# Key weights and first context loaded from ScalarE's queue and turned ahead of x, with half of the first query-key products in the turn banks

### What does this kernel compute?

```python
def _L0_xattn_ref(q, kv, Wq, Wk, Wv, Wo, bo):
    ...
    qh = (q @ Wq).reshape(B, N, NUM_HEADS, HEAD_DIM).transpose(0, 2, 1, 3)
    kh = (kv @ Wk).reshape(B, M, NUM_HEADS, HEAD_DIM).transpose(0, 2, 1, 3)
    vh = (kv @ Wv).reshape(B, M, NUM_HEADS, HEAD_DIM).transpose(0, 2, 1, 3)
    scores = jnp.einsum('bhnd,bhmd->bhnm', qh, kh) * scale
    attn = jax.nn.softmax(scores, axis=-1)
    out = jnp.einsum('bhnm,bhmd->bhnd', attn, vh)
    out = out.transpose(0, 2, 1, 3).reshape(B, N, INNER)
    return out @ Wo + bo
...
x = x + _L0_xattn_ref(_layernorm(x, axis=-1), ctx_512, L0_xattn_Wq, L0_xattn_Wk, L0_xattn_Wv, L0_xattn_Wo, L0_xattn_bo)
x = x + _L0_attn_ref(_layernorm(x, axis=-1), L0_attn_k, L0_attn_v)
x = x + _L0_ffn_ref(_layernorm(x, axis=-1), L0_ffn_router_w, L0_ffn_w1, L0_ffn_b1, L0_ffn_w2, L0_ffn_b2)
```

### What does the change do?

The loads of `wk` and of context 0 are issued by ScalarE instead of the sync engine, and the second half of `wq` moves up there. TensorE transposes `wk` and context 0 before x instead of behind it. Both halves of `wkT` are now copied by ScalarE. Query-key parts 2 and 3 go to the turn banks instead of the first two score banks, and the scores of tiles 0 and 1 no longer wait for four parts. Queries 4 and 6 move behind the scores of tiles 0 and 1, query-keys 4 and 6 behind those of tiles 2 and 3, and their copies follow on ScalarE and VectorE. `context_hi(0)` moves from ahead of the tiles to behind the exponential of tile 1; the router mean on VectorE moves to tile 3 and its transposes on TensorE to tile 4.

```diff
@@ -312,12 +312,10 @@
...
             sp.dma_start(wq_sb[:, :, 0:BANK], wq_v[:, :, 0:BANK]).then_inc(wq_in[0], 16)
-            sp.dma_start(wk_sb[:, :], wk).then_inc(wk_in, 16)
+            sp.dma_start(wq_sb[:, :, BANK:INNER], wq_v[:, :, BANK:INNER]).then_inc(wq_in[1], 16)
             ctx_v = ctx_in.rearrange("b (p c) d -> b p c d", c=KC)
-            sp.dma_start(ctx_in32[:, 0], ctx_v[0]).then_inc(ctx_ld[0], 16)
             sp.dma_start(rw_sb[:, :], router_w).then_inc(rw_in, 16)
             sp.dma_start(b1_sb[:, :], b1.rearrange("e (m p) -> (e m) p", p=P)).then_inc(b1_in, 16)
-            sp.dma_start(wq_sb[:, :, BANK:INNER], wq_v[:, :, BANK:INNER]).then_inc(wq_in[1], 16)
             sp.dma_start(bo_bc[:, :], bo.rearrange("(a d) -> a d", a=1).to_broadcast([P, D])).then_inc(bo_in, 16)
@@ -494,17 +492,19 @@
...
             pe.wait_ge(consts, 1)
+            pe.wait_ge(wk_in, 16)
+            for m in range(MC):
+                mm = pe.transpose(bank(1, 2 + m // 4)[:, (m % 4) * P:(m % 4 + 1) * P], wk_sb[:, m * P:(m + 1) * P], ident[:, :])
+                if m % 4 == 3:
+                    mm.then_inc(wkT_ps, 1)
+            pe.wait_ge(ctx_ld[0], 16)
+            turn_pair(0, [[ctx_in32[:, 0, c] for c in range(4 * half, 4 * half + 4)] for half in range(2)])
             pe.wait_ge(normed, NJ)
...
             mm.then_inc(xT_ps, 1)
-            pe.wait_ge(wk_in, 16)
-            for m in range(MC):
-                mm = pe.transpose(bank(1, 2 + m // 4)[:, (m % 4) * P:(m % 4 + 1) * P], wk_sb[:, m * P:(m + 1) * P], ident[:, :])
-                if m % 4 == 3:
-                    mm.then_inc(wkT_ps, 1)
@@ -528,16 +528,12 @@
...
             queries(2, bank(0, 1))
-            pe.wait_ge(ctx_ld[0], 16)
-            turn_pair(0, [[ctx_in32[:, 0, c] for c in range(4 * half, 4 * half + 4)] for half in range(2)])
             pe.wait_ge(wkT_ok, 2)
...
             pe.wait_ge(q_dve, 1)
-            query_keys(2, (bank(0, 0), bank(0, 1)))
-            pe.wait_ge(wq_in[1], 16)
-            queries(4, bank(1, PV))
+            pe.wait_ge(turn_dve, 2)
+            query_keys(2, (bank(1, TURN0), bank(1, TURN1)))
@@ -549,7 +545,7 @@
...
-                    pe.wait_ge(qk_lo, max(g + 1, 4 if g < 2 else 0))
+                    pe.wait_ge(qk_lo, g + 1)
                 if g >= 2:
@@ -759,18 +755,19 @@
...
                     scores(g)
+                if g == 0:
+                    pe.wait_ge(wq_in[1], 16)
+                    queries(4, bank(1, PV))
+                if g == 1:
+                    queries(6, bank(1, MISC))
                 if g == 2:
+                    pe.wait_ge(q_act, 2)
+                    pe.wait_ge(qk_lo, 4)
+                    query_keys(4, (bank(1, TURN0), bank(1, TURN1)))
+                if g == 3:
                     pe.wait_ge(q_dve, 2)
                     query_keys(6, (bank(1, PV), bank(1, MISC)))
-                    pe.wait_ge(qk_lo, 6)
-                if g == 0:
-                    queries(6, bank(1, MISC))
-                if g == 1:
-                    pe.wait_ge(q_act, 2)
-                    query_keys(4, (bank(1, TURN0), bank(1, TURN1)))
-                if g == 3:
+                if g == 4:
                     pe.wait_ge(qk_lo, 8)
@@ -843,30 +840,31 @@
...
-            qk_banks = [bank(0, 2), bank(0, 3), bank(0, 0), bank(0, 1)] + [bank(1, n) for n in (TURN0, TURN1, PV, MISC)]
+            qk_banks = [bank(0, 2), bank(0, 3)] + [bank(1, n) for n in (TURN0, TURN1, TURN0, TURN1, PV, MISC)]
...
+            act.dma_start(wk_sb[:, :], wk).then_inc(wk_in, 16)
+            act.dma_start(ctx_in32[:, 0], ctx_in.rearrange("b (p c) d -> b p c d", c=KC)[0]).then_inc(ctx_ld[0], 16)
             def copy_turned(u, dst):
...
+            for half in range(2):
+                act.wait_ge(wkT_ps, half + 1)
+                act.copy(wkT[:, 4 * half:4 * half + 4, :], bank(1, 2 + half)).then_inc(wkT_ok, 1)
+            for half in range(2):
+                copy_turned(half, ctxT[:, 0, 0, half * BANK:(half + 1) * BANK])
             act.wait_ge(xT_ps, 1)
             act.copy(xT[:, :, :], bank(0, 2)).then_inc(xT_ok, 1)
-            act.wait_ge(wkT_ps, 1)
-            act.copy(wkT[:, 0:4, :], bank(1, 2)).then_inc(wkT_ok, 1)
             act.wait_ge(q_ps, 1)
             act.copy(qhT[:, 0:2, :], bank(0, 0)).then_inc(q_act, 1)
-            for half in range(2):
-                copy_turned(half, ctxT[:, 0, 0, half * BANK:(half + 1) * BANK])
             for n in range(4):
                 qk_hi_part(n)
-            act.wait_ge(q_ps, 3)
-            act.copy(qhT[:, 4:6, :], bank(1, PV)).then_inc(q_act, 1)
-            context_hi(0)
@@ -907,9 +905,14 @@
...
                                    accum_out=den[:, g:g + 1]).then_inc(exped, 1)
+                if g == 0:
+                    act.wait_ge(q_ps, 3)
+                    act.copy(qhT[:, 4:6, :], bank(1, PV)).then_inc(q_act, 1)
                 if g == 1:
-                    for n in range(4, 8):
-                        qk_hi_part(n)
+                    context_hi(0)
+                if g in (2, 3):
+                    qk_hi_part(2 * g)
+                    qk_hi_part(2 * g + 1)
                 if g < TILES and queued(g):
@@ -1066,20 +1069,12 @@
...
-            dve.wait_ge(wkT_ps, 2)
-            dve.tensor_copy(wkT[:, 4:8, :], bank(1, 3)).then_inc(wkT_ok, 1)
+            for half in range(2):
+                lo_turned(half, lambda w: ctxT[:, w, 0, half * BANK:(half + 1) * BANK])
             dve.wait_ge(q_ps, 2)
             dve.tensor_copy(qhT[:, 2:4, :], bank(0, 1)).then_inc(q_dve, 1)
-            for half in range(2):
-                lo_turned(half, lambda w: ctxT[:, w, 0, half * BANK:(half + 1) * BANK])
             for n in range(4):
                 qk_lo_part(n)
-            dve.wait_ge(rw_in, 16)
-            link(dve.tensor_reduce(rw_mean[:, :], rw_sb[:, :], AX.X, ALU.add))
-            link(dve.tensor_scalar(rw_mean[:, :], rw_mean[:, :], 1.0 / D, None, ALU.mult))
-            dve.tensor_scalar(rw_sb[:, :], rw_sb[:, :], rw_mean[:, 0:1], None, ALU.subtract).then_inc(rw_ok, 1)
@@ -1182,13 +1177,18 @@
...
                     dve.tensor_scalar(shift[:, g:g + 1], nmax[:, g:g + 1], LOG_PSCALE, None, ALU.add).then_inc(maxed, 1)
-                if g == 0:
+                if g == 1:
                     dve.wait_ge(q_ps, 4)
                     dve.tensor_copy(qhT[:, 6:8, :], bank(1, MISC)).then_inc(q_dve, 1)
-                if g in (1, 2):
-                    qk_lo_part(2 * g + 2)
-                    qk_lo_part(2 * g + 3)
+                if g in (2, 3):
+                    qk_lo_part(2 * g)
+                    qk_lo_part(2 * g + 1)
                 if g == 3:
+                    dve.wait_ge(rw_in, 16)
+                    link(dve.tensor_reduce(rw_mean[:, :], rw_sb[:, :], AX.X, ALU.add))
+                    link(dve.tensor_scalar(rw_mean[:, :], rw_mean[:, :], 1.0 / D, None, ALU.mult))
+                    dve.tensor_scalar(rw_sb[:, :], rw_sb[:, :], rw_mean[:, 0:1], None, ALU.subtract).then_inc(rw_ok, 1)
+                if g == 4:
                     dve.wait_ge(small_ps, 1)
```

### Where does the old version spend its time?

One profiled execution on the slowest core, in us unless ns is written; L12 is line 12 of the kernel. 1 busy time (PEld: TensorE's weight loads), 2 busy tenths in 40 slices (PEclk: granted clock), 3 DMA queues, 4 the chain that ended last, 5 costly groups with the idle time before them and its releaser, 6 DMA issues.

```text
span 255.4 us, 4100 instructions
## 1 busy us (share of the span) xinstructions
PE 226.0 (89%) x1583; PEld 143.2 (56%) x1583; DVE 144.2 (56%) x318; ACT 131.4 (51%) x206; POOL 51.1 (20%) x48
## 2 busy tenths in 40 slices
PE   0899679998999985996999899897998899999994
PEld 0865344554454442573545446755776677777752
DVE  2275875867596784454466513542557776666401
ACT  2265796948858483661393346606507285552200
POOL 2008754333606062042032000001000000000000
PEclk9999999999999999798899999999999599999999
DMA  6999479390883459958709924993508126500001
GB/s 195 347 411 424 139 152 226 67 151 15 164 167 70 94 111 190 170 149 162 207 16 163 326 82 167 343 348 132 157 8 279 55 65 239 192 3 3 0 0 41
DMA packets 62698, 39.78 MB, mean 156 GB/s; under 512 B 49100, under 2 KB 59028, under 8 KB 62356
## 3 DMA queue, kind: packets, MB, share of 16 engines
q1 hardware_dynamic: 62680, 39.53, 56.6%
HBM read 27.21 MB, written 0.26 MB: 108 GB/s over the span
## 4 chain that ended last, share of the span: by engine, by line
PE 61%; DVE 16%; ACT 9%; issue 8%; DMA 2%; SPq 2%; POOL 1%; DVEq 0%; ACTq 0%
PE ps L747 11%; PE ps L557 8%; PE ps L595 6%; PE ps L674 5%; PE ps L726 5%; DVE nmax L1183 5%; PE ps L656 4%; PE ps L493 4%; PE ps L755 3%; PE ps L631 3%; ACT region_p L908 2%; PE ps L513 2%; DVE region_q L1026 2%; DVE region_t L1028 2%; ACT region_t L855 2%
## 5 line engine op out<-in xcount | busy, mean ns | idle before, releaser
L908 ACT ACTIVATE region_p<-ps,shift 128x1024 f32<-128x1024 f32 x32 | 35.9, 1121 | 37.2 <-DVE shift L1184 37.2
L557 PE MATMUL ps<-region_x,region_q 128*128 128x512 f16 x192 | 48.3, 389 | 2.5 <-DVE region_q L1026 1.5
L1183 DVE TENSOR_REDUCE nmax<-ps 128x1 f32<-128x1024 f32 x32 | 39.0, 1219 | 20.1 <-PE ps L557 20.1
L595 PE MATMUL ps<-region_t,region_c 128*128 128x512 f16 x192 | 47.5, 387 | 0.0
L474 POOL TENSOR_TENSOR region_v<-region_p,region_v 128x1024 f16<-128x1024 f32 x16 | 34.1, 2129 | 49.3 <-ACT region_v L882 49.0
L557 PEld LDWEIGHTS ps<-region_x,region_q 128*128 128x128 f16 x192 | 18.4, 100 | 26.5 <-issue 3.6
L595 PEld LDWEIGHTS ps<-region_t,region_c 128*128 128x128 f16 x192 | 18.8, 99 | 19.2 <-issue 2.0
L1028 DVE TENSOR_TENSOR region_t<-ps,region_t 128x512 f16<-128x512 f32 x32 | 20.6, 686 | 9.0 <-ACT region_t L855 9.0
L493 PE MATMUL ps<-ident,region_p 128*128 128x128 f32 x128 | 17.5, 279 | 3.0 <-DVE region_t L1028 3.0
L855 ACT CAST region_t<-ps 128x512 f16<-128x512 f32 x32 | 17.1, 588 | 5.0 <-PE ps L493 5.0
L493 PEld LDWEIGHTS ps<-ident,region_p 128*128 128x128 f32 x128 | 14.8, 143 | 8.2 <-issue 5.7
(11 more groups left out here) (148 smaller groups left out, 319.8 us busy)
## 6 DMA issues: line engine op xcount, KB each, us to landing
region<-in_L_ffn_w_dram SPq DMA_DIRECT2D x6, 1024.0 KB, 5.4
region_c<-in_L_ffn_w_dram SPq DMA_DIRECT2D x3, 1024.0 KB, 4.9
region_q<-in_L_ffn_w_dram SPq DMA_DIRECT2D x3, 1024.0 KB, 5.6
ctx_in<-in_ctx_dram SPq DMA_DIRECT2D x4, 512.0 KB, 6.7
region<-in_L_attn_k_dram SPq DMA_DIRECT2D x1, 2048.0 KB, 15.9
region<-in_L_attn_v_dram SPq DMA_DIRECT2D x1, 2048.0 KB, 18.5
ctx_in<-in_L_ffn_w_dram SPq DMA_DIRECT2D x2, 1024.0 KB, 6.6
region_a<-in_L_xattn_Wq_dram SPq DMA_DIRECT2D x2, 512.0 KB, 5.7
```

The lines of the kernel that those rows point to most:

```text
L557: mm = pe.matmul(score_ps(g)[:, half * BANK:(half + 1) * BANK], qt[:, qw, b, 2 * t:2 * t + 2, :], ctxT[:, cw, b % 2, half * BANK:(half + 1 ...
L595: mm = pe.matmul(bank(1, PV), ctx_sb[:, cw, b, c], pT[:, pw, k % 2, c, :], start=(c == 0 and cw + pw == 0), stop=(c == KC - 1 and cw == 1))
L908: act.activation(probs[:, g % NP, :], score_ps(g), ACT.Exp, bias=shift[:, g:g + 1], accum_out=den[:, g:g + 1]).then_inc(exped, 1)
L1183: link(dve.tensor_reduce(nmax[:, g:g + 1], score_ps(g), AX.X, ALU.max, negate=True))
```

### What were the times without the change?

| what | value |
|---|---|
| median of 3 runs | 257.02 us (256.35 to 257.51) |
| the profiled execution's own time | 257.37 us |
| its span in the trace | 255.4 us |
| busy share: PE, DVE, ACT, POOL | 89%, 56%, 51%, 20% |
| granted TensorE clock, mean | 0.973 |

### Did it help?

Slower: a run takes 3.2% more time than it did.

| what | before | after |
|---|---|---|
| median | 257.21 us (4 runs) | 268.8 us (264.5 to 283.62, 4 runs) |
| ratio, 95% interval | 1 | 1.032 (1.028 to 1.037) |
| profiled execution | 257.37 us, span 255.4 | 264.5 us, span 261.5 |
| busy PE, DVE, ACT, POOL | 226.0, 144.2, 131.4, 51.1 us | 226.4, 145.1, 131.9, 51.0 us |

The kernel is slower by 3.2%, about 8.3 us. Two of its four executions (271.33 and 283.62 us) and the profiled one of the kernel in the last row of the table of experiments were disturbed (a lower clock in the mean, and a longer time); ratios leave such executions out, and of that profile only the first 40 us are read.

What follows compares the result with a forecast made beforehand. The first tiles were taken as a relay of TensorE, VectorE and ScalarE, with GpSimd freeing buffers; tile 2's transposes 7.1 us late, less 1.3 regained, gave +5.8 and 262.8 us, range 259.3 to 265.5.

Steps and rivals of the forecast that it cites:

- The x transposes wait for the context's load and transposes: At the start: query products wait for a 512 KB load and eight transposes, starting near 11.2 us instead of 9.71.
- The price of loads that come in side by side: At the start: half a microsecond, added to 1.04 us of context transposes in the query products' delay.
- GpSimd's unchanged queue: Context subtraction to tile 0's subtraction: 8.9 us, starting near 25.9, ending near 34.8; tile 3's exponential waits for it.
- From tile 3's exponential to the transposes of tile 2: Exponential 1.3, parts 1.0, low part 0.6, mean 0.9, small transposes 0.5: tile 2's transposes at 39.1 us instead of 31.98.
- old gaps: Gaps up to 40 us and later, claimed to regain 1.3 of the 7.1 us delay, leaving +5.8.
- The way to a faster kernel: GpSimd wait hidden behind tile 3's scores, tile 0's earlier start survives: 255 us; faster by over 0.5% given 0.06.

Runs made afterwards that it cites:

- the kernel in the last row of the table of experiments: Kernel after with context 0's cast ahead of the tiles, router mean at tile 2, high halves of query-key parts 6 and 7 before tile 3's exponential: 257.84 us, ratio 1.000.

### Why the kernel is slower, and why the prediction was right in direction and too small in size

**The main cause.** The kernel is 3.2% slower, about 8.3 us, because the exponential of tile 3 became the point on which the first tiles hang, in two ways of about the same price. It starts late: it reuses tile 0's probability buffer, which GpSimd frees with tile 0's low half, and does so only behind the context's low half, the residual, the masks and the slot numbers, and with the cast of context 0 moved behind tile 1's exponential that queue began at 25.10 us instead of 19.85. ScalarE waited 5.94 us for it. And what TensorE needs next was put behind it: the last query-key parts (6 and 7) and the router mean, for which TensorE's small transposes (of the router weights and the bias b1) wait. These stand ahead of tile 2's transposes in TensorE's program, whose input was ready at 27 us. TensorE stood idle for 9.73 us, and when it went on at 39.57 us it ran until shortly before 44 us at half the full clock (granted 0.50). With the cast alone put back ahead of the tiles, the slowdown fell from 3.2% to 1.4%. With the cast back and the router mean at tile 2 it was 1.8%, the same within the noise, and with the high halves of parts 6 and 7 on ScalarE also ahead of tile 3's exponential it was 0.0% (-0.4 to +0.4). In the kernel before, the late cast alone costs 2.2%. The new start alone (`wk` and context 0 loaded from ScalarE's queue and turned ahead of x) costs nothing (0.0%, -0.4 to +0.5). How much of the second half is the router mean's was not separated by time: the parts were not moved with the mean left in place.

**The ledger at the recips** (the spread of the reciprocals of tiles 0 to 3, TensorE's last wait of this stretch, at 38.80 us before and 47.10 after), from the two profiles: tile 0 starts 1.73 us earlier; from tile 0's to tile 3's exponential +4.19 us (14.10 against 9.91); from there to the recips +5.84 us (13.08 against 7.24). Sum +8.30 us.

**Steps of the prediction, one by one.**

- *The x transposes wait for the context's load and transposes; query products start near 11.2 instead of 9.71; tile 0's exponential comes about 1 us earlier.* In kind right, a little too dark: 10.66 us, and tile 0's exponential 1.73 us earlier. The price of loads that come in side by side was put at half a microsecond; x itself came 1.63 us later (VectorE's first work on it at 5.51 us instead of 3.88; 5.11 to 5.86 in every profile with the new start). That hardly showed, since TensorE held the x transposes for the context until 8.93 us, and x was ready for them at 8.60.
- *GpSimd's unchanged queue takes 8.9 us from the start of the context's low half to the end of tile 0's, starts behind tile 1's exponential and holds tile 3's until 34.8 us.* Right: it took 8.8 us (25.10 to 33.9, where the exponential that waited for it could start), and tile 3's exponential started at 34.02. With GpSimd's order alone changed (residual, masks and slot numbers ahead of the context's low half, the cast left late), the stretch from tile 0's to tile 3's exponential was 10.35 us instead of 14.10, as with the cast moved (10.34).
- *From tile 3's exponential to the transposes of tile 2: exponential 1.3, parts 1.0, low part 0.6, router mean 0.9, small transposes 0.5, in all 4.3 us.* The chain was right, and took 6.13 us (34.02 to 40.15); one term was mis-sized: the router mean was put at 0.9 us and took 2.5 (36.95 to 39.47). Its last instruction, 8x256 elements, took 1.91 us instead of 0.34, and ended at 39.47, when GpSimd's low half of context 1 (37.21 to 39.33) had ended. In all three profiles with the mean at tile 2 instead, with no long GpSimd instruction beside it, this instruction took 0.34 us; in the three with it at tile 3 it took 1.91 or 1.92. The Trainium skill, "SBUF — State Buffer", section "Who interferes with whom", says that a VectorE `tensor_scalar` can enter a mode which shares GpSimd's ports, and that the one that comes second is blocked for the other's whole instruction; the two end times agree with that.
- *Of the 7.1 us by which tile 2's transposes would be late, 1.3 are regained by old gaps up to 40 us and later, so +5.8 us.* This is the step that failed. Tile 2's transposes started at 40.15 instead of 31.98, 8.17 us late, and at the recips the lag was 8.30: nothing was regained. The gap of 9.73 us let the granted clock fall to one half, a cost that the sum did not have; the transposes and the scores behind them took 1.97 and 2.40 us instead of 1.04 and 1.46, 1.9 us more. From the transposes to the recips the kernel after took 6.95 us and the kernel before 6.82. Without those 1.9 us it would have been about 5.1 (an estimate from these rows), so the gaps were there to give back 1.7 us, and the lower clock used them up. No run took the clock's share away by itself. Of the 2.5 us between forecast and ledger, 1.1 had come about by the transposes, with the mis-sized router mean as the largest term (+1.6), and 1.4 behind them.
- *The way to a faster kernel, tile 0's head start surviving at 255 us,* would have needed the wait for GpSimd hidden. With that wait taken away by the early cast the kernel was still slower (1.4%), so this was not enough; the order behind tile 3's exponential also stood against it.

**What happened to the 8.3 us later.** In the profiled execution the span grew by 6.1 us only. The lag was 8.4 us when the first products with the value weights started (101.35 before, 109.72 after), 6.7 at the second (107.58 and 114.32), 5.06 at the transposes of the next stage's input (131.89 and 136.95), and 6.1 at the end. The kernel before has two stretches at the lower clock there, and the kernel after ran the same work at the full one (window; length; busy time of PE, PEld, DVE, ACT, POOL; granted clock; DMA share; GB/s). Before:

```profile
102.00:104.00 2.00, 2.00 (x13) 0.79 (x9) 0.49 (x2) 1.44 (x3) 0.00 (x0) 0.54 1.77 177
120.00:122.00 2.00, 2.00 (x6) 0.72 (x5) 0.47 (x1) 0.00 (x0) 0.30 (x1) 0.50 1.01 195
```

After, where the same work stands some 8 and 6 us later:

```profile
108.00:112.00 4.00, 2.28 (x22) 1.53 (x23) 2.86 (x4) 1.07 (x2) 0.00 (x0) 1.00 1.10 191
126.00:130.00 4.00, 4.00 (x21) 1.89 (x20) 2.04 (x4) 0.42 (x2) 0.56 (x1) 1.00 1.01 179
```

TensorE has the same gaps ahead of this work in both kernels (2.79 us before and 2.89 after ahead of the first, 1.95 in both ahead of the second), but the clock stayed at 1.00 only in the kernel after. So in the profile part of the lag was made good by the clock, at places that the change does not touch. By the ratio of 3.2% the kernel lost 8.3 us, as much as at the recips; that this is the same figure is partly luck. Why the other execution that the ratio counts, with a span of 263.6 us, was 2.1 us longer than the profiled one was not seen in a trace.

### What carries over to other kernels?

An operation moved to "where its engine has time" must be followed into the queues that it feeds: the cast took 1.03 to 1.07 us wherever it stood, but an unchanged GpSimd program of 8.8 us hung from it, and the freed buffer at its end gated ScalarE. When an exponential (or any step) can be held up by a buffer, put ahead of it what does not depend on it: two ScalarE instructions, 1.07 us together, moved across it took the ratio from 1.018 to 1.000. And ask of a gap of TensorE two prices, its length and that of the products that may run at the lower clock behind it.

### What did the runs show that was not expected?

- *The granted clock in the profile does not tell all at the start.* The first 16 query products took 3.69 us in four of the profiles with the new start (wk and context 0 loaded from ScalarE's queue and turned ahead of x), but 5.61, 5.54 and 5.78 us in three others, with a granted clock of 1.00 in all. The first of the three:

```profile
11.54 5.61 PE L513 MATMUL ps<-xT,region_a 128*128 128x256 f32 x16 [0.77 <-ACT xT L863]
```

  In it (GpSimd's order changed) tile 0's exponential came at 22.71, where the kernel after had it at 19.92. The kernel before took 3.77 us for those products, and its variant with the late cast 3.83; its TensorE started its first transposes later (7.12 us, against 5.18 after) and ran on from them into the products with next to no pause (0.77 us of one after). So with the new start those products took about 1.9 us more in some profiled executions than in others; the cause is not shown, and whether one and the same kernel varies like that was not seen, as each has one profile.
- *A short gap can also cost the clock.* In the kernel with the cast and the router mean early, TensorE was idle for 4.36 us, and the transposes behind that gap took 1.97 us and the scores 2.77 (1.04 and 1.46 before). In the kernel before, whose gaps between 19 and 37 us are of about 1.0 us at most, the granted clock stayed at 1.00 there.
- *The same work at another time meets the clock differently.* Between the first and the second value products the kernel before took 6.23 us and the one with the early router mean alone 6.22, the kernel after and the one with the cast early alone 4.60. Nothing that was moved stands there, so this is 1.6 us of luck in a comparison of single executions, and the reason to read the recips, at 39 to 48 us, beside the total.
